# Swin block and depthwise convolution: values from padded window pairs, and fewer waits on TensorE

## The edit

Each window in `xT` gets 64 columns, 49 of tokens and 15 of zeros, and the windows are put in the order of their pairs. One product then takes 113 columns of `xT` as weights (49 tokens, 15 gap columns, 49 tokens) in place of two products of 49. The query and key products stream the same tokens through a strided view. Apart from that, a number of TensorE's `wait_ge` are left out, where another wait or the order of the work implies them.

```diff
-        xT = sb("xT", 128, TOK)
+        xT = sb("xT", 128, PAIRS * 128)
+        xT_windows = xT[:].rearrange("p (w u n) -> p u w n", u=2, n=64)[:, :, :, 0:NT]
 scores, half 0:
-                    pe.wait_ge(q_ready, nth(t, 2, 1))
-                    pe.wait_ge(k_copied, nth(t, 1, 0))
+                    if t < 2:
+                        pe.wait_ge(k_copied, nth(t, 1, 0))
                     pe.wait_ge(k0_moved, 32 * (t + 1))
-                    if t > 1:
-                        pe.wait_ge(o_ready, nth(t - 1, 1, 0))
 queries_keys:
-                    pe.matmul(bank[QB[u]][:, 0:HALF], wqk[:, u, :], xT[:, u * HALF:(u + 1) * HALF],
-                              start=True, stop=True).then_inc(q_psum, 1)
+                    pe.matmul(bank[QB[u]][:, 0:HALF].rearrange("p (w n) -> p w n", n=NT), wqk[:, u, :],
+                              xT_windows[:, u], start=True, stop=True).then_inc(q_psum, 1)
...
-                    mm = pe.matmul(bank[4][64 * u:64 * u + 64, 0:HALF], wk12[:], xT[:, u * HALF:(u + 1) * HALF],
-                                   start=True, stop=True)
+                    mm = pe.matmul(bank[4][64 * u:64 * u + 64, 0:HALF].rearrange("p (w n) -> p w n", n=NT), wk12[:],
+                                   xT_windows[:, u], start=True, stop=True)
 values:
-                        for odd in range(2):
-                            w = PAIRS * odd + 2 * q + side
-                            at = (2 * (q % 2) + side) * C
-                            mm = pe.matmul(bank[6 + i][64 * odd:64 * odd + NT, at:at + C],
-                                           xT[:, w * NT:(w + 1) * NT], wv[:], start=True, stop=True)
+                        first = 128 * (2 * q + side)
+                        at = (2 * (q % 2) + side) * C
+                        mm = pe.matmul(bank[6 + i][0:PAIR, at:at + C], xT[:, first:first + PAIR], wv[:],
+                                       start=True, stop=True)
 turn_x1:
-                pe.wait_ge(x1n_rest, nth(t - 1, 1, 0))
+                if 0 in halves:
+                    pe.wait_ge(x1n_rest, nth(t - 1, 1, 0))
 hidden:
-                    elif i == 2:
-                        pe.wait_ge(xt_ready, nth(t + 2, 2, 1))
 second_product:
-                pe.wait_ge(h_ready, nth(t - 1, 6, 3 * half + m))
+                if (half, m) == (0, MC - 1):
+                    pe.wait_ge(h_ready, nth(t - 1, 6, m))
 raw_x1:
-                if half == 0:
-                    pe.wait_ge(pt_ready, nth(t, 3, 2))
-                    if t < NS:
-                        wait(pe, out_ready, nth(t - 4, 2, 0))
-                    else:
-                        pe.wait_ge(ymap_ready, nth(t - 2, 2, 0))
-                else:
+                if t == NS - 1 and half == 0:
+                    pe.wait_ge(out_ready, nth(t - 4, 2, 0))
+                elif t == NS and half == 0:
+                    pe.wait_ge(ymap_ready, nth(t - 2, 2, 0))
+                elif t >= NS - 1:
                     pe.wait_ge(h_ready, nth(t - 1, 6, 5))
 weigh:
-                pe.wait_ge(v_ready[0], nth(t, 1, 0))
-                pe.wait_ge(v_ready[1], nth(t, 1, 0))
-                pe.wait_ge(xt_ready, nth(t + 2, 2, 1))
 turn_x:
-                    wait(pe, s_biased, nth(t, 3, i))
+                    if t == 0:
+                        pe.wait_ge(s_biased, nth(t, 3, i))
 pointwise:
-                if t < NS - 1:
-                    pe.wait_ge(q_ready, nth(t + 1, 2, i))
-                elif t == NS - 1:
+                if t == NS - 1:
...
-                else:
+                elif i == 0:
                     pe.wait_ge(tap_done, nth(strip, 8, 7))
 the copy of x transposed out of PSUM, ScalarE:
-                dst = xT[0:C].rearrange("p (w j r) -> p w j r", w=NWIN, j=WS)[:, windows]
+                dst = xT_windows[0:C, i].rearrange("p w (j r) -> p w j r", j=WS)
```

More of the change, by code:

```diff
@@ L559, in turn_probs @@
                     wait(pe, out_ready, nth(t - 4, 2, 0))
-                    if not has(t - 4):
+                    if t == 0:
                         pe.wait_ge(q_ready, nth(t + 1, 2, 0))
@@ L672, in pointwise @@
                     pe.wait_ge(ymap_ready, nth(NS - 1, 2, 1))
-                else:
+                elif t > NS + 2:
                     pe.wait_ge(h_ready, nth(NS - 1, 6, 5))
@@ L1058, in _ @@
             for tile in (xT, wqk, wk12, wv, w1, wpw):
-                last = dve.memset(tile[C:128], 0.0)
-            last.then_inc(rows_cleared, 1)
+                dve.memset(tile[C:128], 0.0)
+            between = xT[0:C].rearrange("p (w n) -> p w n", n=64)[:, :, NT:]
+            dve.memset(between, 0.0).then_inc(rows_cleared, 1)
             def set_attention():
```

## The computation

```python
xs   = roll(layer_norm(x), (-3, -3))               # windows of 7x7 = 49 tokens, 16x16 windows an image
qkv  = windows @ qkv_w + qkv_b                     # 3 heads of 32
attn = softmax(q * scale @ k.T + bias + mask)
x    = x + roll(attn @ v @ proj_w + proj_b, (3, 3))
x    = x + gelu(layer_norm(x) @ fc1_w + fc1_b) @ fc2_w + fc2_b
y    = conv3x3_depthwise(relu(x)) + dw_bias        # layer 1
y    = batch_norm(y @ pw_kernel + pw_bias)
```

## The kernel as it stood

| | before |
|---|---|
| time, median of 3 runs | 727.07 us (725.51 to 731.46) |
| the profiled execution's own time | 725.85 us |
| span of its slowest core (core 5) | 724.3 us |
| spans of the 8 cores | 716.8 to 724.3 us |
| mean granted TensorE clock, core 5 | 0.984 |
| busy: PE / PEld | 681.0 us (94%) / 507.8 us (70%) |
| busy: DVE / ACT / POOL | 618.7 (85%) / 576.1 (80%) / 375.2 us (52%) |
| PE matmul records | 10436 |
| TensorE waiting for GpSimd's `prob`, whole span | 9.8 us |

### One profiled run, no edit

The page is one execution under the profiler, slowest core; times in us unless marked ns, Lnnn a source line. Parts: engine busy times, 40 slices in busy tenths (PEclk is TensorE's granted clock), DMA queues, the critical chain, the costliest instruction groups (busy, mean ns, idle before and its releaser), DMA issues.

```text
span 724.3 us, 29574 instructions; the slowest of 8 cores (716.8 to 724.3 us)
## 1 busy us (share of the span) xinstructions
PE 681.0 (94%) x10436; PEld 507.8 (70%) x10436; DVE 618.7 (85%) x1635; ACT 576.1 (80%) x1250; POOL 375.2 (52%) x340
## 2 busy tenths in 40 slices
PE   4889999999999998999999999999999999999897
PEld 3466667777777776777677767767777767777576
DVE  6777489889889898788989997899999989998785
ACT  1658887988888897788889878888988878887652
POOL 2854458655655556455554654555565555544310
PEclk9979999999999999999999999999999999999999
DMA  4101001111111110111111111111111111010011
GB/s 99 30 25 30 24 25 47 30 46 46 30 46 42 42 46 29 46 31 47 41 42 30 46 46 29 47 41 42 31 45 47 46 29 40 26 29 29 8 39 55
DMA packets 18346, 28.05 MB, mean 39 GB/s; under 512 B 5196, under 2 KB 11244, under 8 KB 18204
## 3 DMA queue, kind: packets, MB, share of 16 engines
q1 hardware_dynamic: 17916, 25.47, 12.4%
q10 hardware_dynamic: 288, 0.70, 0.3%
HBM read 10.52 MB, written 9.63 MB: 28 GB/s over the span
## 4 chain that ended last, share of the span: by engine, by line
PE 76%; issue 6%; ACT 6%; DVE 4%; POOL 4%; DMA 1%; ACTq 0%; SPq 0%; DVEq 0%; POOLq 0%
PE psum L514 16%; PE psum L702 7%; PE psum L563 6%; PE psum L399 5%; PE psum L442 5%; PE psum L573 5%; PE psum L506 5%; PE psum L684 4%; PE psum L462 4%; PE psum L508 4%; PE psum L507 3%; PE psum L533 3%; PE psum L446 3%; PE psum L485 2%; PE psum L609 2%
## 5 line engine op out<-in xcount | busy, mean ns | idle before, releaser
L1203 DVE SCALAR_TENSOR_TENSOR acc<-ymap,channel_pack,acc 96x784 f32<-96x784 f32 (+3 forms) x329 | 276.7, 843 | 12.4 <-DVE acc L1203 0.5
L1478 POOL TENSOR_TENSOR rstd<-squares,minus_half 112x7 f32<-112x7 f32 x64 | 132.9, 2077 | 229.0 <-DVE squares L1246 229.0
L514 PE MATMUL psum<-hT,lane_pack 128*96 128x336 f32 (+1 forms) x384 | 136.9, 492 | 0.0
L874 ACT ACTIVATE hT<-psum,bfc 128x448 f32<-128x448 f32 (+1 forms) x192 | 100.1, 590 | 16.3 <-PE psum L508 16.1
L1469 POOL TENSOR_TENSOR prob<-prob,srec 128x392 f32<-128x392 f32 x96 | 82.8, 864 | 44.7 <-DVE srec L1181 41.4
L1459 POOL TENSOR_TENSOR prob<-prob,smax 128x392 f32<-128x392 f32 x96 | 84.4, 894 | 37.7 <-DVE smax L1165 35.1
L514 PEld LDWEIGHTS psum<-hT,lane_pack 128*96 128x96 f32 x384 | 60.0, 163 | 42.6 <-issue 27.2
L506 PE MATMUL psum<-x1T_high,w_high 128*128 128x448 f32 (+1 forms) x192 | 80.0, 417 | 2.4 <-DVE x1T_low L1215 2.1
L1155 DVE TENSOR_TENSOR prob<-psum,table 128x392 f32<-128x392 f32 x96 | 51.1, 560 | 22.6 <-PE psum L399 22.5
L1173 DVE TENSOR_REDUCE ssum<-prob 128x8 f32<-128x392 f32 x96 | 52.9, 551 | 19.7 <-ACT prob L805 18.8
L563 PE MATMUL psum<-eye_pack,prob 113*113 113x113 f32 x384 | 58.9, 277 | 10.3 <-POOL prob L1469 9.8
(11 more groups left out here) (126 smaller groups left out, 1408.5 us busy)
## 6 DMA issues: line engine op xcount, KB each, us to landing
out<-o_tile SPq DMA_DIRECT2D x31, 294.0 KB, 2.8
x_in<-x SPq DMA_DIRECT2D x32, 275.6 KB
k<-qk SPq DMA_DIRECT2D x64, 49.0 KB, 1.9
ymap<-ymap SPq DMA_DIRECT2D x32, 85.5 KB, 2.1
x_in<-x SPq DMA_DIRECT2D x32, 10.5 KB
x_in<-x SPq DMA_DIRECT2D x32, 7.9 KB
channel_pack<-by_channel ACTq DMA_DIRECT2D x1, 440.5 KB, 3.1
lane_pack<-by_lane ACTq DMA_DIRECT2D x1, 245.5 KB, 5.1
```

Of the source, the lines that this page charges most:

```text
L514: return pe.matmul(y_tiles[:, first:first + n], w2[:, m, :], hT[:, m, first * PT_:(first + n) * PT_].rearrange("p (j x) -> p j x", j=n), s ...
L874: act.activation(hT[:, m, first * PT_:(first + n) * PT_], bank[HIDDEN_BANKS[i]][:, 0:n * PT_], ACT.Gelu_apprx_tanh, bias=bfc1[:, m:m + 1]) ...
L1203: last = dve.scalar_tensor_tensor(out=dst, in0=src, scalar=taps[:, i:i + 1], in1=dst, op0=ALU.mult, op1=ALU.add)
L1478: pool.tensor_tensor(b["rstd"][:], b["squares"][:], minus_half[0:PT_], ALU.pow)\
```

## A guess before measuring

The prediction took TensorE to bound the kernel in nearly every strip. It summed 727 + 5 (product) - 3 (waits) = 729 us, with query and key products and the copy at zero, and predicted 728.5 us, range 721.5 to 734.

## Timing with the edit

The edit hardly moved the run time (+0.45%).

| | before | after |
|---|---|---|
| median, each over 20 runs | 725.88 us | 729.12 us |
| ratio of the times | | 1.0045 (1.0031 to 1.006) |
| profiled execution, span of its slowest core | 724.3 us (core 5) | 728.6 us (core 4) |
| the strips: first query product of strip 0 to that of strip 31, median of 8 cores | 637.1 us | 639.5 us |
| an undisturbed strip (median of strips 4 to 27) | 20.50 us | 20.66 us |

The kernel is slower by 0.45%. The three rows on strips are worked out from the start times of the records of all eight cores: the step from one strip's first query product to the next one's is a strip; the strips are numbered from 0; what strips lose is the sum of what each takes beyond the core's undisturbed one.

The account below looks back on a forecast made before the run.

Parts of the forecast that it names:

- no clear change: Whole kernel: a time within 1% of before, called the likeliest outcome, chance 0.74; faster or slower by over 1%, 0.13 each.
- +5 us for the product: Values: 16 records at 0.098 us make 1.57 us against 1.42, about 0.15 us a strip more, over 32 strips.
- -3 us for the waits: About 20 waits per steady strip go; at most 0.15 us, say 0.1 us, saved a strip.
- TensorE bounds each strip: Nearly every strip: 76% of the chain of waits is PE, so TensorE instruction costs enter the span 32 times.
- a pace of 98 ns a record: Values product of 113 weight columns: priced like the projection's 112 weight columns, 14 records from 309.70 to 311.07 us.
- the streaming of 392 columns in pieces of 49: Query and key products: the same 392 columns streamed, now in pieces of 49, put at zero.
- a rival of 10 ns for each break: Seven breaks in six stream slots stall 0.4 us a strip, ending at 741 us; slower by over 1% had chance 0.13.
- 0.05 us gaps ascribed to runs of waits: Where short products change kind, two or three places a strip: 0.05 us each that a run of waits could cause.
- a satisfied wait is hidden under the stream: Second layer's products: weight loads follow each other by 0.38, 0.37 us whether a wait stood between or not.

## Afterwards

### Why the prediction held its range, and where it was wrong

The forecast was 728.5 us, no clear change, and 729.1 us was measured; the forecast sum was +5 us for the product and -3 us for the waits. The number is near by errors that cancel.

**The path.** The forecast said that TensorE bounds each strip, so that its own instructions go straight into the span. Right in the main: its share of the chain that ended last is 76% before and 85% after. It left out that TensorE also waits for its own instructions, and that a part of what is added disappears in short gaps.

**The product.** The forecast was 0.15 us a strip more, from a pace of 98 ns a record read off the projection, and from the 15 zero columns loaded too. The mechanism held: the pace is 99 ns, and the load sets it. With half the streamed columns the values took 1.62 instead of 1.66 us, with 98 instead of 113 weight columns 1.46 us. The size was half of what was measured: the rows of TensorE got 0.30 us longer a strip. The forecast multiplied the pace and forgot the ends: the first load no longer runs under the 64-column key product (0.10 us more there, 0.81 instead of 0.71 us), and with that load in the open the 16 records take 1.66 us and not 16 x 0.098 = 1.57. The Trainium skill, "TensorE: Matmul & The Clock Gate", section "LDWEIGHTS (loading the stationary operand)", has load time go with the number of weight columns; the runs agree, with 99 ns at 113 columns and 0.20 us less for 16 records of 98. The forecast put the streaming of 392 columns in pieces of 49 at nothing, against a rival of 10 ns for each break. It was right: the four records of the query product take 1.51 us both before and after.

**What the strip made of it.** Of the 0.30 us only 0.165 us show in an undisturbed strip (20.50 to 20.66 us). The rest comes back where TensorE works on what other engines hand it: the pointwise product takes 1.36 instead of 1.42 us, and the transposes of the probabilities of two heads 0.34 instead of 0.39. These rows are as short when the product alone is put in, and unchanged when only the waits are left out, so it is the longer product that fills gaps there. That the gaps were waits for other engines fits, but they are too short for the profile to name them. The forecast counted none of this. By it the whole run comes to 31 x 0.165 = 5.1 us, which is the forecast's +5 us by luck: it had half of the cost, and nothing of what the gaps take back.

**The waits.** The forecast was -3 us, for 0.05 us gaps ascribed to runs of waits. This step failed. Left out alone, the waits gave 1.0022 (0.9999 to 1.0044) of the time before, and no row of a strip got shorter by more than 0.01 us. That a satisfied wait is hidden under the stream, as the forecast read off the second layer's loads, was right; of the 21 waits that go in a strip five, and not three, stood before that layer's products.

**What was missing, and is the main cause of the measured time.** TensorE gets its instructions in blocks of 256, and the next block sometimes comes late. In the middle of the run (140 to 632 us) of nine profiled executions TensorE never passed a block end less than 1.2 us after the end of the transfer that belongs to it, and all 139 stops over 0.55 us at block ends ended 1.3 to 1.6 us after it. Such a stop takes up to 2.3 us in the middle of the run; behind the longer ones (from 1.4 us), but not behind each, the clock is at 1.2 instead of 2.4 GHz for 3.4 or 6.8 us. Which ends are hit depends on where they fall, and so on the number of instructions in a strip: 695 before, 642 after.

In the 24 strips of the middle the kernel before loses 9.8 us to disturbances, the changed one 4.8 us, which alone would have made it as fast as before. On the other side stand a stop near 57 us, 2.4 us on most cores, with the slow clock from 59.3 to 66.2 us on core 4 (strip 2, 22.8 to 26.7 us), and one near 646 us, of 0.9 to 2.3 us on six cores. Three kernels show that the place of the ends does this, and not the work:

- The product with all waits kept has 663 instructions a strip, loses 2.6 us in the middle, and takes 720.9 us: 0.9932 (0.9916 to 0.9949) of the time before, though its undisturbed strip is as long as after.
- The changed kernel with each left-out wait replaced by one that waits for nothing has 663 as well, and takes 720.97 us.
- The changed kernel with 97 more satisfied waits at TensorE's start, and nothing else, runs its strips in 631.1 instead of 639.5 us. Its whole time was 732.9 us all the same, because it starts 6.0 us later and its slowest cores ran the last 20 us at half clock.

So the change as a whole is slower by 0.45% because it pays 0.165 us a strip for the wider product, and because leaving out the waits moves block ends to places where TensorE stops; the 8 us between 729.1 and 721.0 us are that second part. With the product alone, fewer stops than before more than paid for the product. This does not hang on the profiled executions, of which the one before was not among the quickest (721.9 us for a core in the mean). Over the recorded executions a core took 719.4 us in the mean before (38 executions), 724.0 after (19), 718.0 with the product alone (4), 718.0 with waits for nothing (8), and 722.2 with the waits left out alone (10).

The Trainium skill, "Runtime: NRT & Kernel Launch", section "Instruction fetch mechanics", has blocks of 16 KB or 256 instructions, as seen here (87 packets for 22,449 instructions). It also calls the crossing of a block end mostly hidden. Here it is, for most ends (4278 of the 4417 in the middle of the run took at most 0.55 us); but not where the transfer ended less than about 1.3 us ahead.

**What stays open.** What sets the start of a transfer was not tried: it began between 2.2 us before and 7.3 us after the block end ahead of it was passed. So the place of an end does not foretell a stop. The values are weighed in a stretch of 192 loads and products in 1.0 us. 18 of the 24 ends that fell 180 to 182 places behind its start stopped the kernel before, for 1.4 to 2.2 us, and those at 183 passed with 0.2 us at most; with the product alone ends at 177 passed with 0.5 us at most, and with the waits left out alone ends at 176 cost 1.9 us in the median. What fills the 1.3 to 1.6 us between the end of a transfer and the next instruction is open too, and so is the slow end of some cores in the kernel with 97 more waits.

### What to carry to other kernels

Before halving a product count, price the new one by its weight columns and ask which load used to hide under its neighbour: two 49-column products side by side took 83 ns, one of 113 columns takes 99 ns. When a change of some tenths of a per cent alters the number of instructions in a loop with dense stretches of short ones, give its parts a run each, and one with idle instructions in the old places, before crediting or blaming the work. Leaving out satisfied waits is no gain in itself; number TensorE's records and look for "issue" stops at one remainder of 256.

### What the runs showed of the hardware that was not expected

- Stops at the ends of fetched blocks: 0.6 to 2.3 us in the middle of a run, at one remainder of 256, and only 166 to 229 instructions behind the start of a stretch of 192 instructions in 1.0 us. TensorE goes on 1.3 to 1.6 us after the end of the transfer; the transfer itself took 0.92 us near 284 us.
- A stop of 2.0 us was followed, 1.8 us after its end, by 3.4 us at half clock, in which the projection of 14 records took 289.9 - 287.6 = 2.3 us instead of 1.4. The strip took 24.3 instead of 20.5 us, so this stop cost about twice its length.
- 97 satisfied waits in a row stood about 106 ns apart at the start and put off the first query product by 6.0 us, while single ones between long products cost nothing that can be seen.
- Streaming 392 columns as eight pieces of 49 out of 64 costs nothing: the query product takes 1.51 us both ways.
